# Expert stage of an audio-tower block: two scatters in flight within an expert, a kept expert register, 71 blocks

**Profiler page.** How to read it: one execution, slowest core, us unless ns; L and a number is a source line. 1 busy time by engine, 2 the same in 40 slices (tenths; PEclk the granted TensorE clock), 3 DMA queues, 4 the chain that set the end, 5 groups by cost and what they waited for, 6 DMA issues and landing times. The chain is left out here.

```text
span 1486.5 us, 31975 instructions
## 1 busy us (share of the span) xinstructions
PE 1376.9 (93%) x10161; PEld 1075.0 (72%) x10162; DVE 813.7 (55%) x1574; ACT 775.6 (52%) x2986; POOL 613.4 (41%) x736
## 2 busy tenths in 40 slices
PE   6999999999998699999999999972689999999996
PEld 6988898898887577878787878762456666666654
DVE  5555545544555377777777777747333333333332
ACT  6676766767675177777777777751122222222221
POOL 2456644454442132323232323215445555555553
PEclk9999999999998699999999999985799999999998
DMA  7233433243222412121212121219655555555554
GB/s 269 65 128 127 136 118 106 92 133 108 90 99 85 169 43 79 59 82 56 85 56 85 56 85 56 76 45 303 198 94 92 97 88 96 86 97 89 95 86 70
DMA packets 73100, 151.70 MB, mean 102 GB/s; under 512 B 13424, under 2 KB 15088, under 8 KB 72688
## 3 DMA queue, kind: packets, MB, share of 16 engines
q0 software_dynamic: 32256, 79.78, 23.7%
q1 hardware_dynamic: 40816, 71.56, 14.7%
HBM read 81.81 MB, written 69.50 MB: 102 GB/s over the span
## 5 line engine op out<-in xcount | busy, mean ns | idle before, releaser
L663 ACT ACTIVATE b_probs<-b_bank,b_neg_max 128x128 f32<-128x128 f32 x512 | 179.3, 403 | 61.3 <-DVE b_neg_max L764 61.3
L252 ACT ACTIVATE a_probs<-a_bank,a_neg_max 128x64 f32<-128x64 f32 x512 | 152.7, 406 | 77.3 <-DVE a_neg_max L334 77.3
L1336 PE MATMUL d_bank<-halves,d_xg_T_hi 128*128 x576 | 188.4, 409 | 2.3 <-DVE d_xg_T_lo L1260 2.3
L1160 POOL DMA_INDIRECT out<-d_y,d_idx_out x72 | 116.0, 1611 | 148.2 <-DMA out<-d_y,d_idx_out 110.6
L590 POOL TENSOR_TENSOR b_rstd<-b_var,b_minus_half 128x1 f32<-128x1 f32 x64 | 35.1, 548 | 326.6 <-DVE b_var L723 323.9
L386 PE MATMUL a_bank<-a_x_hi,wqkv_hi 128*128 128x256 f32 x512 | 145.7, 285 | 12.4 <-DVE wqkv_lo L293 9.9
L1352 PE MATMUL d_bank<-weights_arena,d_hidden_T 128*128 x288 | 143.3, 620 | 10.5 <-issue 8.6
L386 PE MATMUL a_bank<-a_x_hi,wqkv_lo 128*128 128x256 f32 x512 | 145.4, 284 | 0.0
L386 PE MATMUL a_bank<-a_x_lo,wqkv_hi 128*128 128x256 f32 x512 | 145.4, 284 | 0.0
L252 ACT ACTIVATION_READ_ACCUMULATOR a_probs<-a_bank,a_neg_max 128x1 f32 x512 | 138.4, 300 | 0.0
L245 ACT ACTIVATE a_k_blk<-a_bank,a_bqk_sb 32x256 f32<-32x256 f32 x256 | 119.3, 466 | 33.2 <-PE a_bank L386 30.0
(11 more groups left out here) (198 smaller groups left out, 3522.4 us busy)
## 6 DMA issues: line engine op xcount, KB each, us to landing
halves<-halves_dram POOLq DMA_DIRECT2D x16, 1024.0 KB, 13.9
a_x_raw<-x_pairs SPq DMA_DIRECT2D x16, 512.0 KB, 4.1
weights_arena<-w POOLq DMA_DIRECT2D x32, 256.0 KB, 3.3
h_dram<-h_out SPq DMA_DIRECT2D x32, 256.0 KB, 2.0
h1b_dram<-a_h1b SPq DMA_DIRECT2D x32, 256.0 KB, 4.2
halves_dram<-chunk_hi POOLq DMA_DIRECT2D x32, 256.0 KB, 2.3
halves_dram<-chunk_lo POOLq DMA_DIRECT2D x32, 256.0 KB, 2.9
next_h<-h_dram SPq DMA_DIRECT2D x32, 256.0 KB, 2.8
```

The costliest lines, as they stand in the source:

```text
L252: last = nc.scalar.activation(probs[a][:, h, :], bank[2 * a + i][:, (h % 8) * SEG:(h % 8 + 1) * SEG], ACT.Exp, bias=neg_max[a][:, h:h + 1] ...
L663: last = nc.scalar.activation(probs[:, g, j, :], bank[g][:, j * P:(j + 1) * P], ACT.Exp, bias=neg_max[:, h:h + 1], accum_out=sums[:, h:h + 1])
L1160: pool.indirect_dma_start(out_dram, bass.IndirectOffsetOnAxis(idx_out[par][:, 0:1], 0), y[par][:], None, compute_op=ALU.add).then_inc(adde ...
L1336: last = nc.tensor.matmul(bank[2 + par][:], x[:, kt], w, start=n == 0, stop=n == 3 * KT - 1)
```

**Old kernel.**

| | before |
|---|---|
| median of three runs | 1483.35 us (1482.72 to 1488.88) |
| profiled execution: own time, span | 1488.04 us, 1486.5 us |
| busy share PE, DVE, ACT, POOL | 93%, 55%, 52%, 41% |
| scatter, L1160 | x72, 116.0 us busy, 148.2 us idle ahead, 110.6 of it ended by the scatter's DMA |
| gather, L1151 | x72, 73.0 us busy, 62.3 us idle ahead |
| chain that ended last: scatter's DMA, gather's DMA | 12%, 3% of the span |

**Reference program.**

```python
logits = xf @ router_w.T
topk_vals, topk_idx = jax.lax.top_k(logits, 2)
topk_weights = softmax(topk_vals)
gate = silu(einsum('nd,edf->enf', xf, w1)); value = einsum('nd,edf->enf', xf, w2)
expert_out = einsum('enf,efd->end', gate * value, w3)
out = sum(expert_out[topk_idx, tok] * topk_weights[..., None], axis=1)
h = h + out.reshape(B, S, D)
```

**Change tried.** Two counters `added[0]` and `added[1]` (even and odd blocks) take the place of one. Scatter b always waits for the scatters up to b-2; how far it waits for the other parity's counter is a number from a table, made on VectorE and loaded into a GpSimd register: all scatters up to b-1 where block b-1 has another expert, all up to b-3 where it has the same (such blocks share no token). The first four blocks wait as before. Odd and even blocks have padding rows of their own. TensorE hands the expert register of up(b) on to down(b), and loads it anew for down only at the start of each pass of the loop of four blocks and ahead of the rest. There are 71 blocks and not 72, so the loops end with a remainder written out.

```diff
-NBLOCK = 2 * T // P + NE
+NBLOCK = 2 * T // P + NE - 1
+TAIL = (NBLOCK - 1) // 4 * 4
...
-            def scatter(b, par):
-                pool.tensor_copy(idx_out[par][:], index[:, 1, bass.ds(b, 1)]).then_inc(idx_out_done, 1)
+            def scatter(b, slot, rolled=False):
+                par = slot % 2
+                pool.tensor_copy(idx_out[slot][:], index[:, 1, bass.ds(b, 1)]).then_inc(idx_out_done, 1)
                 pool.wait_ge(idx_out_done, b + 1)
                 pool.wait_ge(y_done, b + 1)
-                if not isinstance(b, int) or b > 0:
-                    pool.wait_ge(added, 16 * b)
+                if rolled:
+                    pool.wait_ge(added[par], 8 * (b - par))
+                    pool.wait_ge(added[1 - par], pool.value_load(others[0:1, bass.ds(b, 1)], min_val=16, max_val=8 * NBLOCK + 8))
+                elif b > 0:
+                    pool.wait_ge(added[par], 16 * (b // 2))
+                    pool.wait_ge(added[1 - par], 16 * ((b + 1) // 2))
                 pool.sem_inc(pool_held, 1)
-                pool.indirect_dma_start(out_dram, bass.IndirectOffsetOnAxis(idx_out[par][:, 0:1], 0), y[par][:], None,
-                                        compute_op=ALU.add).then_inc(added, 16)
+                pool.indirect_dma_start(out_dram, bass.IndirectOffsetOnAxis(idx_out[slot][:, 0:1], 0), y[par][:], None,
+                                        compute_op=ALU.add).then_inc(added[par], 16)
...
-            four(0, True)
-            with pool.Fori(1, NBLOCK // 4 - 1) as u:
+            four(0, False)
+            with pool.Fori(1, TAIL // 4 - 1) as u:
                 four(u, True)
-            four(NBLOCK // 4 - 1, False)
-            pool.wait_ge(added, 16 * NBLOCK)
+            for b in range(TAIL - 4, NBLOCK):
+                scatter(b, b % 4, True)
+                if b + 4 < NBLOCK:
+                    gather(b + 4, b % 4)
+            for par in range(2):
+                pool.wait_ge(added[par], 16 * ((NBLOCK + 1 - par) // 2))
...
+            step(V.tensor_tensor(same[:, 1:], expert_f[:, 1:], expert_f[:, :NBLOCK - 1], ALU.is_equal))
+            V.scalar_tensor_tensor(others[:, 1:], same[:, 1:], -16.0, others_all[0:1, 1:], ALU.mult, ALU.add).then_inc(experts_known, 1)
...
-                    dve.wait_ge(added, 16 * (b - 1))
+                    dve.wait_ge(added[par], 8 * (b - par))
                 V.tensor_scalar(y[par][:], bank[6 + par][:], wg[par][:], None, ALU.mult).then_inc(y_done, 1)
...
-            def down(b, par):
-                e = expert_of(b)
+            def down(b, par, e):
...
-            with pe.Fori(1, NBLOCK // 4 - 1) as u:
+            with pe.Fori(1, TAIL // 4) as u:
+                e = expert_of(4 * u - 1)
                 for k in range(4):
-                    iteration(4 * u + k, k, True, True, True)
+                    e = iteration(4 * u + k, k, True, True, True, e)
...
+        "others_all": rows(16.0 * ((np.arange(NBLOCK) + 1) // 2)),
```

More of the change, by code:

```diff
@@ L1005, in routed_experts @@
         bank = [ctx.enter_context(nc.psum_tensor(f"d_bank{i}", [P, 512], F32)) for i in range(8)]
-        ident, before, expert_m8, expert_low, rows_full, part_1, part_pad, assign_ik, col = (small[n] for n in NEXT_TABLES)
+        ident, before, expert_m8, expert_low, rows_full, part_1, pad_row, assign_ik, col, others_all = (small[n] for n in NEXT_TABLES)
         before_16, ones = rb("before_16", [P, P], BF16), rb("ones", [P, P], BF16)
@@ L1038, in routed_experts @@
         expert = sb("expert", [1, NBLOCK], U32)
+        same, others = rb("same", [1, NBLOCK]), sb("others", [1, NBLOCK], U32)
         idx_in = [sb(f"idx_in{i}", [P, 1], U32) for i in range(4)]
-        idx_out = [sb(f"idx_out{i}", [P, 1], U32) for i in range(2)]
+        idx_out = [sb(f"idx_out{i}", [P, 1], U32) for i in range(4)]
         xg = [sb(f"xg{i}", [P, XROW]) for i in range(4)]
@@ L1066, in routed_experts @@
         hidden_T_full, hidden_T_taken = sem("hidden_T_full"), sem("hidden_T_taken")
-        down_full, y_done, added = sem("down_full"), sem("y_done"), sem("added")
+        down_full, y_done, added = sem("down_full"), sem("y_done"), [sem(f"added{i}") for i in range(2)]
         halves_flat = halves.rearrange("p s h n -> p (s h n)")
@@ L1078, in _ @@
             sp.wait_ge(zeroed, 1)
-            sp.dma_start(out_dram[T:T + P, :], zero[:]).then_inc(pad_rows, 16)
+            for i in range(2):
+                sp.dma_start(out_dram[T + i * P:T + (i + 1) * P, :], zero[:]).then_inc(pad_rows, 16)
             sp.wait_ge(weights_ready, 1)
@@ L1117, in _ @@
             iteration(0, 0, True, False, True)
-            with act.Fori(0, NBLOCK // 2 - 1) as u:
+            with act.Fori(0, TAIL // 2) as u:
                 b = 2 * u + 1
@@ L1121, in _ @@
                 iteration(b + 1, 0, True, True, True)
-            iteration(NBLOCK - 1, 1, True, True, False)
-            iteration(NBLOCK, 0, False, True, False)
+            for b in range(TAIL + 1, NBLOCK):
+                iteration(b, b % 2, True, True, b < NBLOCK - 1)
+            iteration(NBLOCK, NBLOCK % 2, False, True, False)
         @block.gpsimd
@@ L1143, in _ @@
             pool.wait_ge(weights_out, 16)
-            pool.wait_ge(pad_rows, 16)
+            pool.wait_ge(pad_rows, 2 * 16)
             def gather(b, slot):
@@ L1159, in scatter @@
                 pool.sem_inc(pool_held, 1)
-                pool.indirect_dma_start(out_dram, bass.IndirectOffsetOnAxis(idx_out[par][:, 0:1], 0), y[par][:], None,
-                                        compute_op=ALU.add).then_inc(added, 16)
+                pool.indirect_dma_start(out_dram, bass.IndirectOffsetOnAxis(idx_out[slot][:, 0:1], 0), y[par][:], None,
+                                        compute_op=ALU.add).then_inc(added[par], 16)
             for b in range(4):
                 gather(b, b)
-            pool.wait_ge(experts_known, 1)
+            pool.wait_ge(experts_known, 2)
@@ L1166, in _, with four @@
             for e in sorted(set(range(NE)) - set(EARLY)):
                 load_halves(e)
-            def four(u, more):
+            def four(u, rolled):
                 for k in range(4):
-                    scatter(4 * u + k, k % 2)
-                    if more:
-                        gather(4 * u + k + 4, k)
-            four(0, True)
-            with pool.Fori(1, NBLOCK // 4 - 1) as u:
-                four(u, True)
-            four(NBLOCK // 4 - 1, False)
-            pool.wait_ge(added, 16 * NBLOCK)
+                    scatter(4 * u + k, k, rolled)
+                    gather(4 * u + k + 4, k)
@@ L1248, in _ @@
             step(V.tensor_scalar(unused[:], listed[:, 0], 0.0, None, ALU.is_equal))
-            step(V.scalar_tensor_tensor(index_f[:, 1], unused[:], part_pad[:], token[:], ALU.mult, ALU.add))
+            step(V.tensor_tensor(unused[:], unused[:], pad_row[:], ALU.mult))
+            step(V.tensor_tensor(index_f[:, 1], unused[:], token[:], ALU.add))
             V.tensor_copy(index[:], index_f[:]).then_inc(routed, 1)
@@ L1289, in _ @@
                 iteration(b, b, True, b > 0, True)
-            with dve.Fori(1, NBLOCK // 4 - 1) as u:
+            with dve.Fori(1, TAIL // 4) as u:
                 for k in range(4):
                     iteration(4 * u + k, k, True, True, True)
-            for b in range(NBLOCK - 4, NBLOCK):
+            for b in range(TAIL, NBLOCK):
                 iteration(b, b % 4, True, True, b < NBLOCK - 1)
-            iteration(NBLOCK, 0, False, True, False)
+            iteration(NBLOCK, NBLOCK % 4, False, True, False)
         @block.tensor
@@ L1313, in _ @@
             pe.wait_ge(routed, 1)
-            pe.wait_ge(experts_known, 1)
+            pe.wait_ge(experts_known, 2)
             def transpose_x(b, slot):
@@ L1353, in down, with iteration @@
                 last.then_inc(down_full, 1)
-            def iteration(b, k, is_up, is_down, nxt):
+            def iteration(b, k, is_up, is_down, nxt, e_before=None):
                 e = expert_of(b) if is_up else None
@@ L1364, in iteration @@
                 if is_down:
-                    down(b - 1, (k + 1) % 2)
+                    down(b - 1, (k + 1) % 2, e_before)
+                return e
             transpose_x(0, 0)
+            e = None
             for b in range(4):
-                iteration(b, b, True, b > 0, True)
-            with pe.Fori(1, NBLOCK // 4 - 1) as u:
+                e = iteration(b, b, True, b > 0, True, e)
+            with pe.Fori(1, TAIL // 4) as u:
+                e = expert_of(4 * u - 1)
                 for k in range(4):
-                    iteration(4 * u + k, k, True, True, True)
-            for b in range(NBLOCK - 4, NBLOCK):
-                iteration(b, b % 4, True, True, b < NBLOCK - 1)
-            iteration(NBLOCK, 0, False, True, False)
+                    e = iteration(4 * u + k, k, True, True, True, e)
+            e = expert_of(TAIL - 1)
+            for b in range(TAIL, NBLOCK):
```

(11 more changed lines are left out.)

**Forecast.** Serial scatters were taken to bound the loop at 5.66 us a block, with TensorE and a two-block loop close behind. Gains of 10.5 us (65 blocks), 5.7 us (one block) and some 5 us (last scatters), about 21 us, gave 1462 us, range 1449 to 1475.

**Outcome.** About level: a run takes 0.34% less time than it did.

The changed kernel takes 1480.99 us (median of 20 runs, 1477.51 to 1484.31) against 1486.34 us before (20 runs): ratio 0.9966, 95% interval 0.9956 to 0.9975. That is 5 us less where 21 were forecast, and outside the range. The profiled execution has a span of 1479.2 us.

A forecast was written before the change was run, and what follows sets the result against it.

The forecast's parts named there:

- about 65 blocks 0.16 us faster each: Block loop: from 5.66 us a block to about 5.5 us once the scatter's wait is lifted, 10.5 us in all.
- one block less: Loop end: 71 blocks in place of 72 save 5.7 us.
- the last scatters overlapping: End of the kernel: the last scatters, each 4.91 us and one after the other, overlap for some 5 us.
- a load of 0.3 to 0.5 us: GpSimd, behind the wait for y: estimated cost of the new register load, from 0.17 us visible on TensorE.
- a load that is nearly free: Faster case: the register load on GpSimd costs almost nothing, TensorE's 5.3 us a block is reached, about 1449 us.
- the two-block loop: y, scatter, gather, transpose, down, y: 11.32 us now, 10.6 us without 0.53 and 0.17 us, before the new load.
- the vanished wait: Between y and its scatter: 1.31 us now, about 0.78 us for a scatter that waits for nothing, so 0.53 us saved.
- the 1.5 us that it named: Slower case: a GpSimd register load of about 1.5 us makes the two-block loop 12.1 us, about 1498 us; slower had chance 0.06.
- The serial scatters: Block loop before the change: each scatter waits for the last to land, setting 5.66 us a block, 4.74 us of it transfer.
- TensorE as the next limit: Block loop: TensorE's own work, without 0.36 us of idle time, is about 5.30 us a block.

**Why the prediction was wrong.**

The forecast was 1462 us by three terms: about 65 blocks 0.16 us faster each, 10.5 us; one block less, 5.7 us; the last scatters overlapping, 5 us. The measured gain is 5.4 us in the medians and 7.6 us between the starts of the last scatters in the two profiled executions. There the 64 blocks of the loop between the first four and the last three became 2.9 us slower, and not 10 us faster; the other two terms came in. "Period" below is the mean distance from one scatter to the next in the loop.

**The main cause.** The change takes the wait for the previous scatter away and puts a register load in its place, behind the wait for y, where it delays y's scatter and the gather queued behind it. Moving that load ahead of the waits, with nothing else changed, brought the kernel from 1481.07 to 1463.19 us on one chip. So the load's place costs 18 us, and that is why the loop won nothing. It is not the whole miss: the forecast had counted a load of 0.3 to 0.5 us, and by its own sum a load that is nearly free gave 1449 us, where the kernel with the load hidden takes 1463. Of the 19 us between the forecast and the measured time, some 14 thus lie in a gain that was counted too high, and 5 in the load.

**The step that failed: the price of the load on the two-block loop, and what the wait had cost there.** The prediction added up a loop over two blocks: y of a block, its scatter, the gather behind it in GpSimd's queue, the transpose of those rows, down, y. It put the load at 0.3 to 0.5 us, from the 0.17 us that a similar load leaves visible on TensorE, and let the vanished wait save 0.53 us, from one scatter that began 1.31 us after its y and from 0.78 us for a free one. The 0.78 us came from the written-out end; inside the loop no scatter of the trace before left sooner than 0.99 us after its y. Over the loop's blocks the median from y to scatter was 1.22 us before, 1.01 us with the wait lifted and the load moved ahead of the waits, and 1.63 us in the changed kernel. So the wait had cost 0.21 us, not 0.53, and the load costs 0.62 us, the queue's share of it included. With 0.41 us more on the loop over two blocks, and the 0.17 us that the kept register saves taken off, the loop is 0.24 us longer and not shorter: 0.12 us a block by the sum, 0.05 us measured (5.70 to 5.75 us). The prediction's own loop came back to its old 11.32 us at a load of 0.7 us; the 1.5 us that it named was the price for ending 15 us slower, and no load between was looked at. With the smaller gain, 0.6 us was enough to cancel it.

**What it left out.** It held GpSimd's own queue for no limit at all. With the load exposed the queue is one: ahead of 24 of 54 scatters of the changed kernel y was done no later than the copy of the scatter's indices, and with the load off y's path but still exposed in the queue, between the waits for that copy and for y, the kernel took 1470.46 us, against 1465.11 us with the load ahead of both waits.

**What held.** The serial scatters did set the pace before, though by less than was read and not alone: on one chip the kernel with the serial waits kept and no load had a period of 5.59 us and took 1474.30 us, and with the wait lifted and the load hidden it was 5.47 us and 1460.73 us. In the trace before, from 1100 to 1420 us, the scatter's DMA has 46.5% of the chain that ended last, and TensorE's matmuls have some 30%. The block that went is worth what was said: alone it brought the time from 1479.62 to 1473.36 us, 6.3 us. The distance from scatter 68 to scatter 70 fell from 11.71 to 7.47 us, 4.2 us, and putting the serial waits back, with the load left where it is, cost 4.65 us in all. Only there do scatters overlap: in the loop of the changed kernel none began less than 5.37 us after the one before it, and they land within 5.0 us. TensorE as the next limit held too: with the load hidden and both index copies moved from GpSimd to VectorE the period was 5.39 us, where 5.30 was read. The kept register removed its idle time ahead of the down matmuls, but the time came back as waiting for gathered rows (11.3 us from 1100 to 1420 us, 1.9 us before); with the load hidden, loading it anew cost 5.7 us.

**What stays open.** How the changed kernel stands beside the one before on a chip with faster scatters was not seen. By the time, two thirds of the load's cost lie on y's path and a third in the queue; by the medians from y to scatter (1.63, 1.38 and 1.01 us) it is 0.25 against 0.37 us, so the split isn't settled. What holds the single slow block that every trace has near the middle of the loop (6.6 to 7.1 us at block 39) wasn't tried; in the traces of the kernel before, of the changed one and of the one with the load hidden, 1.46 us of it lie on GpSimd between its last wait and its next instruction, where 0.57 to 0.74 us are usual before, and what fills them isn't shown.

**What to carry to other kernels.**

When a wait is loosened by a value that has to be loaded, ask where the load stands. Here, behind the wait for y, it lay open with 0.6 us a block; ahead of the waits the sequencer ran it while the gather still worked, and the kernel was 18 us faster. Price such a load by its whole duration on its own engine, not by what stays visible on another one. And before counting a removed wait as gain, check whether the two transfers would overlap at all, list all limits within a few tenths of a microsecond, the queue of the issuing engine among them, and take medians over the blocks, not one block's gap.

**What the runs showed of the hardware.**

A register load from SBUF in GpSimd's queue, its operations in the changed kernel (ns min/median/max, 1100 to 1420 us):

```profile
L1164 POOLq FUSED_REGOPS  x112: 37/101/165, 1102.3 to 1418.7; - x112
L1164 POOLq TENSOR_LOAD <-d_others x56: 285/288/298, 1102.4 to 1418.4; - x56
L1164 POOLq SEQ_ASSERT  x56: 18/18/26, 1102.9 to 1418.9; - x56
```

The load proper is 288 ns; with two register operations, the assertion of its bounds and the gaps between them it is 0.6 us of the sequencer (1251.05 to 1251.65 in one block). On TensorE the same kind of load takes a median of 302 ns (with the register loaded anew for down), and 0.17 us of idle time had shown before. The Trainium skill (Runtime: NRT & Kernel Launch, Instruction fetch mechanics) gives about 200 ns for a register load from HBM in the runtime's preamble; no run here shows one from HBM, and those from SBUF took longer.

Lifting the wait did not slow the transfers: a scatter landed in 4.8 us (median) before and in the changed kernel, a gather in 3.6 and 3.5 us. For two scatters at once this says nothing of the loop, where they did not overlap; of the last three of the changed kernel the second began 4.34 us behind the first and the third 3.13 us behind the second, and they landed in 4.4 to 4.9 us. A gather that started 0.31 us after GpSimd was done with the scatter, and not 1.05 us, took longer to land, 4.2 us (median; the version with the index copies on VectorE).

Scatters landed in 4.6 us on one chip and in 4.7 to 4.8 us on the others, and the kernel before, which waits for each, was some 5 to 8 us faster there. The kernel with the load hidden shows both landings, 4.6 us on that chip and 4.8 us on two others.
